# Activation table sets loaded by hand in a fused eight-core transformer kernel

## The edit

```diff
+SILU_SET, EXP_SET, GELU_SET = "silu_and_others", "natural_log_exp_and_others", "gelu_and_others"
...
         def _(act):            # opening block
+            nc.scalar.preload_act_table_set(SILU_SET)
             m.copy_hT(act, 0, 0)
...
             m.silu_gate(act, 0, 1, 3)
+            nc.scalar.preload_act_table_set(EXP_SET)
             a.exp_q(act, 0, 0)
...
             a.copy_vT(act, LAYERS - 1, 1)
+            nc.scalar.preload_act_table_set(SILU_SET)
+            a.copy_G(act, LAYERS - 1, 1)
             m.top_tanh(act, 1, 0)
-            a.copy_G(act, LAYERS - 1, 1)
             m.copy_hsT(act, 1, 0)
...
+            nc.scalar.preload_act_table_set(EXP_SET)
             for n in REST:
                 follow.act(act, n)
...
+    AFTER_FRONT = (GELU_SET, EXP_SET)
...
         if n == 9:             # act_front of the state-space layer, t = sequence
+            nc.scalar.preload_act_table_set(SILU_SET)
             act.wait_ge(z_in_psum, t + 1)
...
             nc.scalar.activation(u_act[:, u], conv[:].rearrange("p c q l -> p c (q l)"), ACT.Silu).then_inc(u_ready, 1)
+            nc.scalar.preload_act_table_set(AFTER_FRONT[t])
...
                         exponential(act, l, 1, 3)          # local run
+                        nc.scalar.preload_act_table_set(GELU_SET)
                         copy_prob_T(act, l, 1, 0)
                         gate(act, l, 0, 0)
...
                         if not more and follow:
+                            nc.scalar.preload_act_table_set(EXP_SET)
                             follow.act(act, 12)
                         if more:
                             copy_qkT(act, l + 1, 0, 0, QUERIES)
                             copy_qkT(act, l + 1, 0, 1, QUERIES)
+                            nc.scalar.preload_act_table_set(EXP_SET)
```

## The program it belongs to

```python
x = x + 0.5 * moe(norm(x))            # top-1 of 8 experts: sigmoid of the top logit, silu(g) * u
x = x + linear_attention(norm(x))     # 6 layers: softmax(q, axis=1), softmax(k, axis=2)
x = x + 0.5 * moe(norm(x))
x = x + 0.5 * local(norm(x))          # 2 layers: windowed softmax attention, then a * gelu(g)
x = x + state_space(norm(x))          # silu(z), silu(conv); dt = softplus(.); exp(dt * A); scan
x = x + 0.5 * local(norm(x))
```

## The kernel as it stood

| | before |
|---|---|
| median of 3 runs | 502.12 us (500.44 to 502.14) |
| profiled execution's own time | 498.4 us |
| its span, slowest core | 496.6 us |
| PE busy | 384.1 us (77%) |
| DVE busy | 339.9 us (68%) |
| ACT busy | 252.1 us (51%) |
| POOL busy | 182.9 us (37%) |
| ACT_TABLE_LOAD | 20, 1.28 us each |

### Profiler output for the unedited kernel

One profiled execution on the slowest core, in us unless ns is written; L12 is line 12 of the kernel. 1 busy time (PEld: TensorE's weight loads), 2 busy tenths in 40 slices (PEclk: granted clock), 3 DMA queues, 4 the chain that ended last, 5 costly groups with the idle time before them and its releaser, 6 DMA issues. The chain is left out here.

```text
span 496.6 us, 7783 instructions; the slowest of 8 cores (494.3 to 496.6 us)
## 1 busy us (share of the span) xinstructions
PE 384.1 (77%) x2696; PEld 289.5 (58%) x2704; DVE 339.9 (68%) x841; ACT 252.1 (51%) x725; POOL 182.9 (37%) x160
## 2 busy tenths in 40 slices
PE   5889889888887896868773687777778789686895
PEld 5657767655754684546663465554465467453685
DVE  2476766665958748596462998799975964859633
ACT  1333345433277653675636556754514756368551
POOL 1034334101618128181010544464961721817201
PEclk9998999999899899999997787987888999999989
DMA  8920000000000000000000000000000000000000
GB/s 241 338 99 1 1 2 1 1 1 1 0 2 1 1 1 0 2 1 2 1 0 1 1 2 0 0 1 0 1 1 0 1 2 2 1 1 0 1 1 21
DMA packets 1046, 9.14 MB, mean 18 GB/s; under 512 B 112, under 2 KB 112, under 8 KB 752
## 3 DMA queue, kind: packets, MB, share of 16 engines
q1 hardware_dynamic: 1008, 8.65, 5.4%
HBM read 8.39 MB, written 0.26 MB: 17 GB/s over the span
## 5 line engine op out<-in xcount | busy, mean ns | idle before, releaser
L1890 POOL TENSOR_TENSOR loc_qk_sb<-loc_qk_sb,loc_by_sin_sb 128x512 f32<-128x512 f32 x28 | 38.9, 1389 | 76.4 <-DVE loc_by_sin_sb L1742 76.4
L1397 POOL TENSOR_TENSOR ssm_read_sb<-ssm_state_sb,ssm_c_row_sb 128x512 f32<-128x512 f32 x32 | 41.7, 1306 | 55.7 <-ACT ssm_c_row_sb L1376 25.8
L1902 POOL TENSOR_TENSOR loc_inv_norm_sb<-loc_ss_sb,neg_half_sb 128x8 f32<-128x8 f32 x32 | 55.6, 1744 | 14.9 <-DVE loc_ss_sb L1754 14.4
L186 PE MATMUL psum<-pack_first_sb 128*128 128x128 f32 x348 | 51.7, 309 | 6.2 <-DMA pack_first_sb<-pack_first 6.2
L186 PEld LDWEIGHTS psum<-pack_first_sb 128*128 128x128 f32 x348 | 50.4, 225 | 8.9 <-DMA pack_first_sb<-pack_first 6.2
L1865 ACT ACTIVATE loc_prob_sb<-psum,loc_neg_top_sb 128x128 f32<-128x128 f32 x128 | 45.3, 384 | 18.4 <-DVE loc_neg_top_sb L1773 18.2
L1186 PE MATMUL psum<-ssm_read_sb,pack_first_sb 128*128 128x256 f32 x128 | 41.5, 458 | 2.5 <-DVE ssm_gated_sb L1268 2.5
L1600 PE MATMUL psum<-pack_loc_sb,loc_hT_sb 128*128 128x512 f32 x64 | 33.4, 634 | 3.5 <-ACT loc_hT_sb L1838 3.5
L1763 DVE SCALAR_TENSOR_TENSOR loc_qk_sb<-loc_inv_norm_sb,loc_qk_sb 128x512 f32<-128x512 f32 x32 | 28.3, 901 | 9.7 <-POOL loc_inv_norm_sb L1902 9.7
L1186 PEld LDWEIGHTS psum<-ssm_read_sb,pack_first_sb 128*128 128x128 f32 x128 | 27.0, 234 | 7.1 <-POOL ssm_read_sb L1397 3.2
L1739 DVE TENSOR_TENSOR loc_qk_sb<-psum,rot_cos_sb 128x512 f32<-128x512 f32 x32 | 21.8, 682 | 13.3 <-PE psum L1600 13.3
(11 more groups left out here) (207 smaller groups left out, 919.9 us busy)
## 6 DMA issues: line engine op xcount, KB each, us to landing
pack_loc_sb<-pack_loc SPq DMA_DIRECT2D x1, 4232.0 KB, 26.9
pack_lin_sb<-pack_lin SPq DMA_DIRECT2D x1, 1926.0 KB, 13.0
pack_moe_sb<-pack_moe SPq DMA_DIRECT2D x1, 768.0 KB, 7.1
pack_ssm_sb<-pack_ssm SPq DMA_DIRECT2D x1, 679.0 KB, 28.0
pack_first_sb<-pack_first SPq DMA_DIRECT2D x1, 332.0 KB, 5.0
x_sb<-x SPq DMA_DIRECT2D x1, 256.0 KB, 3.3
out<-x_sb SPq DMA_DIRECT2D x1, 256.0 KB, 2.0
```

Of the source, the lines that this page charges most:

```text
L186: k.nc.tensor.matmul(out[:, 0:P], k.ident[:], k.ident[:], start=True, stop=True)
L1397: nc.gpsimd.tensor_tensor(read[:, s], state[:, s], c_row[:, s:s + 1, :].broadcast_to([P, C, W]), ALU.mult).then_inc(read_ready, 1)
L1890: nc.gpsimd.tensor_tensor(qk[:, j, half], qk[:, j, half], by_sin[:, j, half], ALU.add)\
L1902: nc.gpsimd.tensor_tensor(inv_norm[:, s, j, of(b)], ss[:, s, j, of(b)], k.neg_half[:, 0:HEADS], ALU.pow)\
```

## Measured

New time over old: 0.9873, so faster.

| | before | after |
|---|---|---|
| median | 501.77 us (500.44 to 502.14) | 495.81 us (493.26 to 496.42) |
| ratio | | 0.9873, 95% interval 0.9825 to 0.9921 |
| profiled execution's own time | 498.4 us | 495.81 us |
| ACT_TABLE_LOAD on ScalarE | 20 | 15 |
| spans of the 8 cores in the profile | 494.3 to 496.6 us | 484.9 to 494.0 us |

The ratio makes it 6.4 us faster (4.0 to 8.8 us). Executions in which one die ran at a much lower clock, one of the changed kernel's four among them, are left out of every median, ratio and mean. The forecast was 3.9 us less and 498.2 us.

The account below looks back on a forecast made before the run. The prediction took the kernel as bound by a dependency chain that changes engine every microsecond or so. Terms: 2.2 + 1.2 + 0.6 + 0.3 - 0.4 = 3.9 us less, giving 498.2 us, range 495.5 to 500.8.

Parts of the forecast that it names:

- The main cause: Block boundary, first softplus to first scan: one load in the idle time before the Relu saves 2.2 us, then 1.2 more.
- The step that failed: Local layers: exponential load at 441.65 and its twin at 205.22 move ahead of a wait; both together give 0.6 us.
- The forecast of nothing around the second softplus: State-space stage: two more loads go, but VectorE waits there for TensorE's warm-up products, not ScalarE; gain nothing.
- The gelu loads: Loads ahead of Gelu stay, on a ScalarE without idle time; gain nothing.
- the Silu loads: Opening: the Silu loads give about 0.3 us.
- the delayed tanh: Opening: the tanh, now behind the copy of G, costs about 0.4 us.
- The forecast's strongest rival: Delayed tanh and Relu cost fully, warm-up products fall badly, granted clock drops in a stage: 504 us; slower given 0.06.

## Review

### Why the prediction was right on the boundary and too small in all

**The main cause was named and sized right.** Before the change three loads of 1.28 us stood on the path where the first local run ends and the state-space scan begins: ahead of the exponential and of the logarithm of the softplus, and ahead of the first decay behind the boundary. One load ahead of the Relu replaces them. The forecast was 2.2 us up to the softplus sum and 1.2 us behind it. Measured: 36.7 to 34.5 us at full clock, and 6.42 to 5.22 us in all eight cores, 3.4 us in all. This part alone, with every other load where it was, gave a ratio of 0.9923 (3.9 us, 1.7 to 6.1); the whole change without this part gave 0.9957. In the changed kernel itself the first stretch is 35.0 us, as some of it fell to the lower granted clock.

**A load costs what the row says.** Around the load ahead of the softplus's exponential, in the kernel before:

```profile
261.99 0.48 ACT L1352 ACTIVATE ssm_soft_sb<-psum,pack_ssm_sb 128x256 f32<-128x256 f32 x1
...
262.49 1.28 ACT L1355 ACT_TABLE_LOAD   x1
...
263.78 0.63 ACT L1355 ACTIVATE ssm_soft_sb<-ssm_soft_sb 128x512 f32<-128x512 f32 x1
```

The activation before the load ends at 262.47, and the exponential starts 0.01 us after the load has ended, 1.31 us later in all. The Trainium skill, in ScalarE: Activation LUTs, section What ACT_TABLE_LOAD costs, gives the load about 1283 ns, as measured here, and adds a drain of about 1380 ns, 2.66 us for each switch. No such drain shows in these 1.31 us, and the measurement decides. The same page, in Table sets: the hidden batching unit, says that one set has exponential and logarithm; the trace agrees: softplus ran with one load.

**The step that failed: the exponential loads of the local layers.** The forecast took VectorE's idle time, 0.28 us, for what each is worth, and 0.6 us for the two. With the load put back behind the copy the layer's stretch is 25.57 us instead of 24.69: 0.88 us each, 1.8 us for the two. The wait was only the first part. Started about 0.36 us later, VectorE's division falls into GpSimd's addition and takes 1.46 us instead of 0.69; started earlier it goes first, and the addition takes 1.79 us instead of 1.27 on an engine that has time. The kernel before showed both already: in the first layer of each local run its division starts 0.03 us ahead of the addition and takes 0.69 us. The Trainium skill, in GPSIMD Engine Reference, section Specifications, says that GpSimd shares its SBUF interfaces with VectorE, with contention when a VectorE instruction has two SBUF inputs; by that rule, the division, with two inputs in SBUF, is such an instruction, and the trace agrees.

**The forecast of nothing around the second softplus was right of the loads and missed the clock.** With both loads back in the changed kernel the stretch stayed at 24.55 us. Yet the kernel before took 25.73 us. VectorE waits there for TensorE's warm-up products, and 10.2 us of the stretch lay at the lower granted clock before, 6.8 us after. The reason given was right; that "no load on the path" also means "no change of the stretch" was not. Nor was it the earlier start alone: a kernel with the boundary's 3.4 us and no load here took 25.7 us in five of its eight cores. Which part of the change moved the clock is not shown.

**The gelu loads** gave nothing, as forecast: the stretch from a local run's first row maxima to its second layer's, which has one of them, is 62.0 to 62.3 us before and after at the same clock.

**The opening** came out near its small terms, in part by luck. The forecast was 0.3 us gained by the Silu loads and 0.4 us lost by the delayed tanh. VectorE's scaling that uses the tanh comes 0.4 to 0.5 us later, near the forecast. No stretch got shorter where the Silu loads had stood. The 0.2 us that come back do so right behind the tanh: VectorE's next update by the linear attention starts 0.95 us behind the scaling in most cores before the change and 0.68 us in most cores after it, as the copy of G that it depends on now goes first.

**The sum.** The loads and the new order are worth 3.4 + 2 x 0.9 + 0.2 - 0.4 = 5.0 us, not 3.9. The term of the local layers was 1.2 us too small; the whole gap between the measured 6.4 us and the forecast is 2.5 us, and a gain of 5.0 us would have stayed inside the forecast's range. The measured 6.4 us has 4.0 to 8.8 as its interval, so 5.0 fits. Taken over all eight cores instead of the slowest, the mean span was 496.0 us in eight executions of the kernel before and 490.4 us in three of the changed one, 5.6 us less. The remaining 1.4 us are not explained; TensorE's clock alone can move one stretch by more than that (23.3 to 25.7 us around the second softplus, on one instruction stream). In the profiled execution five of the eight cores lost again most of what the loads gave: from the last scan to the second local run's second layer core 0 took 83.4 us, where most cores before took 78.8 us, and core 3 77.4 us, on the same instructions. Their rows in the view of stretches (last scan to the second run's first row maxima, then to its second layer's), core 0 first:

```profile
355.52:372.97 17.45, 13.40 (x95) 11.23 (x94) 10.03 (x18) 2.28 (x5) 7.87 (x6) 0.80 0.00 1
372.97:438.94 65.97, 53.92 (x427) 38.37 (x428) 43.06 (x98) 37.73 (x112) 27.39 (x20) 0.90 0.00 1
```

```profile
352.83:368.05 15.22, 12.06 (x101) 9.97 (x100) 10.02 (x18) 3.62 (x7) 7.85 (x6) 1.00 0.01 1
368.05:430.24 62.19, 49.97 (x427) 36.28 (x428) 42.98 (x99) 37.59 (x112) 27.03 (x20) 0.97 0.00 1
```

The granted clock is 0.80 and 0.90 in the one, 1.00 and 0.97 in the other, and the span of the program is 494.0 and 484.9 us. The forecast's strongest rival, a granted clock that drops in a stage, is what these five cores show, at a cost of 4.6 us each and not with its 504 us. The slowest core sets the metric, so the profile shows 2.6 us less than before where the loads are worth 5.0. What decides that one core's clock falls there and another's does not was not tried, and how much of the median it costs or gives stays open.

### What to carry to other kernels

Count a table load only where the next engine waits for the function behind it: here 3 of 20 loads held 3.4 us, and two more stood where a shift of about 0.36 us set off a collision. Where one set has both functions of a chain, load it once, into the idle time ahead of the chain's first instruction, and look behind block boundaries, where every engine is waiting. When VectorE's wait is short, look at what GpSimd starts beside it before taking the wait as the gain, and look for the same pair of instructions elsewhere in the trace in the other order.

### What was not expected of the hardware

- A VectorE product of two SBUF tensors (128x512) takes 0.69 us alone and 1.46 us when GpSimd's addition of the same size has begun 0.36 us earlier; when VectorE starts first, by 0.02 to 0.03 us, it keeps 0.69 us and the addition takes 1.79 us, where it takes 1.27 us if it starts first.
- One program, one execution, eight cores: spans from 484.9 to 494.0 us, with mean granted clocks of 0.954 and 0.936 for the two. In the kernel with the boundary's part alone, one stretch of the scan takes 25.7 us with 10.2 us at the lower clock, 24.6 us with 6.8 or with 3.4, and 23.3 us with none: where the low stretch falls counts as well as its length.
- In the kernel before, products meant to keep the clock high ended the wait at the second softplus, and they were themselves slow (4.52 us for what took 3.58 us after), in part at the lower clock.
